# Attention with the scores of four row groups at once, the values in one run, and another order of the engines' work

**Profiler page.** One profiled execution on the slowest core, in us unless ns is written; L12 is line 12 of the kernel. 1 busy time (PEld: TensorE's weight loads), 2 busy tenths in 40 slices (PEclk: granted clock), 3 DMA queues, 4 the chain that ended last, 5 costly groups with the idle time before them and its releaser, 6 DMA issues. The chain is left out here.

```text
span 32062.8 us, 711581 instructions
## 1 busy us (share of the span) xinstructions
PE 29580.6 (92%) x268504; PEld 13607.4 (42%) x268504; DVE 25143.7 (78%) x27502; ACT 24522.8 (76%) x26129; POOL 9712.9 (30%) x9868
## 2 busy tenths in 40 slices
PE   8888888999989989998998999899899889989999
PEld 5555555543333433443333344344344334433333
DVE  7777777789979988997997999799799889952102
ACT  7777777789979988997997999799799889941010
POOL 0000000034434434443443444344344444421000
PEclk9999999999999999999999999999999999999999
DMA  1111111189989999998999999899899999999757
GB/s 28 26 26 26 25 26 26 25 154 175 175 165 175 175 170 171 175 176 164 174 176 169 171 176 176 163 175 175 164 175 175 174 166 175 176 274 326 227 186 246
DMA packets 2326266, 4890.58 MB, mean 153 GB/s; under 512 B 632624, under 2 KB 764720, under 8 KB 2322608
## 3 DMA queue, kind: packets, MB, share of 16 engines
q0 software_dynamic: 1224320, 3655.97, 63.8%
q1 hardware_dynamic: 945328, 923.48, 10.7%
q10 hardware_dynamic: 154112, 270.62, 2.3%
HBM read 746.01 MB, written 497.03 MB: 39 GB/s over the span
## 5 line engine op out<-in xcount | busy, mean ns | idle before, releaser
L879 PE MATMUL surf_ps<-surf_u,surf_matf 64*64 64x512 f32 x184960 | 20206.0, 595 | 1608.5 <-ACT surf_Cc L926 503.2
L879 PEld LDWEIGHTS surf_ps<-surf_u,surf_matf 64*64 64x64 f32 x184960 | 8439.8, 134 | 13375.5 <-issue 13242.7
L983 POOL DMA_DIRECT2D surf_u<-surf_ds x4080 | 3478.3, 1163 | 3694.7 <-DVE surf_ds L1046 3332.7
L967 POOL DMA_DIRECT2D surf_p2q<-surf_p2q x1360 | 1984.5, 1459 | 7496.4 <-DVE surf_Hc L1062 7476.3
L1187 PE MATMUL conv_ps<-conv_rows,conv_w 128*96 128x512 f32 x8256 | 3556.0, 593 | 165.6 <-DVE conv_rows L1208 113.2
L1053 DVE SCALAR_TENSOR_TENSOR surf_rH<-surf_Hc,surf_dt_ab,surf_rH 128x1024 f32<-128x1024 f32 x1360 | 1746.6, 1284 | 1964.1 <-ACT surf_rH L909 1597.0
L961 POOL DMA_DIRECT2D surf_Hc<-surf_m x1360 | 1707.8, 1256 | 3457.1 <-DMA surf_Hc<-surf_Ha 2951.5
L934 ACT ACTIVATE surf_p2q<-surf_pq 128x2048 f32<-128x2048 f32 x1360 | 2592.3, 1906 | 152.5 <-DVE surf_pq L1018 148.5
L976 POOL DMA_DIRECT2D surf_nK<-surf_B x1360 | 1333.8, 981 | 4236.0 <-ACT surf_B L938 4039.7
L971 POOL DMA_DIRECT2D surf_Hc<-surf_Ha x1360 | 2408.2, 1771 | 0.9 <-DMA surf_nK<-surf_B 0.9
L1187 PEld LDWEIGHTS conv_ps<-conv_rows,conv_w 128*96 128x96 f32 x8256 | 1344.9, 163 | 2376.8 <-issue 2367.3
(11 more groups left out here) (92 smaller groups left out, 43227.6 us busy)
## 6 DMA issues: line engine op xcount, KB each, us to landing
surf_p2q<-surf_p2q POOLq DMA_DIRECT2D x1360, 512.0 KB, 10.6
surf_Hc<-surf_Ha POOLq DMA_DIRECT2D x1360, 512.0 KB, 12.3
surf_nK<-surf_B POOLq DMA_DIRECT2D x1360, 512.0 KB, 11.6
surf_Hc<-surf_m POOLq DMA_DIRECT2D x1360, 512.0 KB, 9.0
surf_u<-surf_ds POOLq DMA_DIRECT2D x1360, 256.0 KB, 5.3
surf_u<-surf_ds POOLq DMA_DIRECT2D x2720, 128.0 KB, 7.6
conv_rows<-hidden SPq DMA_DIRECT2D x688, 256.0 KB, 3.9
hidden<-conv_outs ACTq DMA_DIRECT2D x688, 192.0 KB, 4.5
```

The source lines that it names most:

```text
L879: mm = pe.matmul(ps[out, t, :], matf[rows, mat, :], u[rows, k, t, off + 2:off + 2 + W], start=(i == 0), stop=(i == len(taps) - 1))
L967: pool.dma_start(buf("p2", par), buf("q2", par), accum_op=ALU.add).then_inc(g_sum, 16)
L983: pool.dma_start(u[rows, k, t, 2:W + 2].rearrange("p a w -> p (a w)"), ds[found, t, :], accum_op=ALU.add).then_inc(u_added, 16)
```

**Old kernel.**

| what | us |
|---|---|
| median of 3 executions | 32072.46 (32072.08 to 32109.36) |
| the profiled execution, its time | 32064.44 |
| the profiled execution, its span | 32062.8 |
| PE busy over the span | 29580.6 (92%) |
| DVE busy over the span | 25143.7 (78%) |
| ACT busy over the span | 24522.8 (76%) |

**Task.**

```python
# --- layer 0 (x: B, 16, H, W), 2 heads of 8 channels, windows of 8x8 = 64 pixels
x = x + depthwise_conv3x3(x, pos_w) + pos_b
shortcut = xt = tokens(x)
y = xt @ color1.T * alpha1 + beta1
win = windows(y)                                   # (windows, 64, 16)
q, k, v = heads(win @ qkv_w.T + qkv_b);  q = q * hd ** (-0.5)
attn = softmax(einsum('bhnd,bhmd->bhnm', q, k), axis=-1)
out = einsum('bhnm,bhmd->bhnd', attn, v) @ proj_w.T + proj_b
x = shortcut + unwindows(out)
h1 = gelu((x @ color2.T * alpha2 + beta2) @ fc1_w.T + fc1_b)
x = x + (h1 @ fc2_w.T + fc2_b)
# --- layer 1: ten steps of a curvature flow with Sobel derivatives
# --- layers 2 and 3: two 3x3 convolutions each, relu between them, plus the layer's input
```

**Change tried.** The 16 score matmuls of a run now cover four row groups and half the windows instead of two row groups and all windows; the score tile, the exponentials' tile and the maxima are laid out for that, and VectorE's and ScalarE's operations on them keep their size. The values of all four column groups are made in one run of 64 matmuls instead of two runs of 32. The order of the work in each engine's slot is another, and the waits that guard shared buffers follow it. The last bias is added ahead of time to the bias of the projection and taken back out of the bias of fc1, and VectorE's last sum writes the output rows directly, without `y_sb` and ScalarE's copy.

```diff
-        pr = sb("pr", [P, RG, WC * HEADS, N])
-        mx = sb("mx", [P, RG, WC * HEADS])
+        pr = sb("pr", [P, 2, RG, WC // 2 * HEADS, N])
+        mx = sb("mx", [P, 2, RG, WC // 2 * HEADS])
...
-        y_sb = sb("y", [P, T])
...
-        ps_s = [psum(f"s{k}", [P, WC, P]) for k in range(2)]
+        ps_s = psum("s", [P, RG, WC // 2, P])
...
-        TURNS = [(1, 0), (0, 0), (0, 1), (1, 1), (3, 1), (2, 1), (3, 0), (2, 0)]
...
+        TURNS = [(2, 0), (1, 0), (0, 0), (1, 1), (3, 0), (3, 1), (2, 1), (0, 1)]
...
-                sp.wait_ge(row_copied, (k + 1) * 2)
+                sp.wait_ge(y_done, (k + 1) * 2)
...
-            def scores(i, par, p):
...
-                if p == 0:
+            def scores(i, par, half):
...
+                if half == 0:
                     pe.wait_ge(q_split, i + 1)
                     pe.wait_ge(k_split, i + 1)
-                    wait(pe, sub_done[2], i)
-                    wait(pe, sub_done[3], i)
+                    wait(pe, sub_done[1][0], i)
+                    wait(pe, sub_done[1][1], i)
                 else:
-                    pe.wait_ge(sub_done[0], i + 1)
-                    pe.wait_ge(sub_done[1], i + 1)
-                for w in range(WC):
-                    for rg in (2 * p, 2 * p + 1):
-                        mm = pe.matmul(ps_s[rg % 2][:, w, :],
-                                       qx[32 * rg:32 * rg + 32, par, w].rearrange("p r n -> p (r n)"),
-                                       kx[32 * rg:32 * rg + 32, par, :, w * N:(w + 1) * N], start=True, stop=True)
-                mm.then_inc(s_made[p], 1)
+                    pe.wait_ge(sub_done[0][0], i + 1)
+                    pe.wait_ge(sub_done[0][1], i + 1)
+                for w in range(WC // 2):
+                    k = half * (WC // 2) + w
+                    for rg in range(RG):
+                        mm = pe.matmul(ps_s[:, rg, w, :],
+                                       qx[32 * rg:32 * rg + 32, par, k].rearrange("p r n -> p (r n)"),
+                                       kx[32 * rg:32 * rg + 32, par, :, k * N:(k + 1) * N], start=True, stop=True)
+                mm.then_inc(s_made[half], 1)
...
-                pe.wait_ge(exp_done[rg], i + 1)
+                pe.wait_ge(exp_done[half][rg // 2], i + 1)
                 wait(pe, t_copied, turned(i, rg, half))
                 for w in range(WC // 2):
-                    a = 2 * (w + half * (WC // 2))
-                    mm = pe.transpose(ps_t[:, w, :], pr[:, rg, a:a + 2, :].rearrange("p h m -> p (h m)"), ident[:, :])
+                    mm = pe.transpose(ps_t[:, w, :], pr[:, half, rg, 2 * w:2 * w + 2, :].rearrange("p h m -> p (h m)"), ident[:, :])
...
-            def values(i, par, p):
...
-                pe.wait_ge(t_copied, i * 8 + (p * 4 + 4))
-                if p == 0:
-                    pe.wait_ge(v_split, i + 1)
-                    wait(pe, o_done, i)
+            def values(i, par):
...
+                pe.wait_ge(t_copied, i * 8 + 8)
+                pe.wait_ge(v_split, i + 1)
+                wait(pe, o_done, i)
                 for w in range(WC):
                     for r in range(2):
-                        for rg in (2 * p, 2 * p + 1):
+                        for rg in range(RG):
                             mm = pe.matmul(ps_o[32 * rg:32 * rg + 32, w * N:(w + 1) * N],
                                            vx[:, par, r, w, rg].rearrange("p a h d -> p (a h d)"),
                                            pt[:, par, rg, w, r * N:(r + 1) * N], start=(r == 0), stop=(r == 1))
-                mm.then_inc(pv_made[p], 1)
+                mm.then_inc(pv_made, 1)
...
-                    after(pe, (k_split, i + 2), (y_done, i - 1))
-                    after(pe, (v_split, i + 1))
+                    after(pe, (y_done, i - 1), (k_split, i + 2))
+                    after(pe, (q_split, i + 2))
...
-                after(pe, (x2_done, i - 2), (q_split, i - 1))
+                after(pe, (x2_done, i - 2), (v_split, i - 1))
...
-                after(pe, (y_done, i - 3), (rec_made, i - 2), (k_split, i - 1))
+                pe.wait_ge(conv_step, (i + 1) * STEPS_OF_CONV)
+                after(pe, (rec_made, i - 2), (k_split, i - 1))
...
-                after(pe, (q_split, i + 1), (x2_done, i - 1))
+                after(pe, (gelu_done[1], i - 2), (q_split, i))
...
-                after(pe, (rec_made, i + 1))
+                after(pe, (k_split, i + 3), (rec_made, i + 1))
...
-                after(pe, (gelu_done[1], i - 1), (v_split, i))
+                after(pe, (v_split, i + 1), (gelu_done[1], i - 1))
...
             def slot(i, turn4):
...
-                value(i - 1, o)
+                query(i, par)
+                fc2(i - 3, o)
+                turn(i - 1, 3, 0)
+                fc1(i - 2, par, 0)
+                scores(i, par, 0)
+                turn(i - 1, 3, 1)
+                fc1(i - 2, par, 1)
                 turn(i - 1, 2, 1)
-                scores(i, par, 0)
-                fc1(i - 2, par, 0)
-                values(i - 1, o, 0)
-                turn(i - 1, 3, 0)
-                fc1(i - 2, par, 1)
-                turn(i - 1, 2, 0)
+                turn(i - 1, 0, 1)
                 scores(i, par, 1)
+                value(i, par)
                 sums(i - 1, o)
+                values(i - 1, o)
+                turn(i, 2, 0)
+                project(i - 1)
                 turn(i, 1, 0)
-                values(i - 1, o, 1)
                 turn(i, 0, 0)
-                project(i - 1)
-                turn(i, 0, 1)
-                fc2(i - 2, par)
+                key(i + 1, o)
                 turn(i, 1, 1)
-                query(i + 1, o)
-                turn(i, 3, 1)
-                key(i + 1, o)
             every_slot(pe, slot)
...
-            def exps(i, rg):
...
-                act.wait_ge(sub_done[rg], i + 1)
-                act.activation(pr[:, rg].rearrange("p a m -> p (a m)"), pr[:, rg].rearrange("p a m -> p (a m)"),
-                               ACT.Exp).then_inc(exp_done[rg], 1)
+            def exps(i, half, p):
...
+                act.wait_ge(sub_done[half][p], i + 1)
+                pair = pr[:, half, 2 * p:2 * p + 2].rearrange("p g a m -> p (g a m)")
+                act.activation(pair, pair, ACT.Exp).then_inc(exp_done[half][p], 1)
...
-                               ACT.Gelu, bias=b_fc1[:, 0:1]).then_inc(gelu_done[p], 1)
...
-            def to_rows(i, turn4):
...
-                half, side = turn4 // 2, turn4 % 2
-                if side == 0:
-                    wait(act, out_stored[half], (i - turn4) * (4 * WR))
-                act.wait_ge(y_done, i + 1)
-                act.activation(out_rows[:, half, :, side * CW:(side + 1) * CW].rearrange("p y (w x) -> p w y x", x=WS),
-                               y_sb[:, :].rearrange("p (w y x) -> p w y x", y=WS, x=WS), ACT.Copy).then_inc(row_copied, 1)
+                               ACT.Gelu, bias=b_hid[:, 0:1]).then_inc(gelu_done[p], 1)
...
             def slot(i, turn4):
...
-                exps(i - 1, 2)
-                move_t(i - 1, o, 0, 1)
-                move_t(i - 1, o, 1, 1)
-                split_q(i, par)
                 move_t(i - 1, o, 3, 1)
-                split_k(i, par)
                 move_t(i - 1, o, 2, 1)
-                split_v(i - 1, o)
-                gelu(i - 2, par, 0)
-                to_rows(i - 3, (turn4 - 3) % 4)
-                move_t(i - 1, o, 3, 0)
                 gelu(i - 2, par, 1)
                 act.preload_act_table_set("natural_log_exp_and_others")
-                move_t(i - 1, o, 2, 0)
-                exps(i, 1)
-                exps(i, 0)
+                move_t(i - 1, o, 0, 1)
+                exps(i, 0, 1)
+                exps(i, 0, 0)
+                reciprocals(i - 1)
+                split_v(i, par)
+                move_t(i, par, 2, 0)
+                exps(i, 1, 0)
                 move_t(i, par, 1, 0)
-                reciprocals(i - 1)
-                exps(i, 3)
+                exps(i, 1, 1)
                 move_t(i, par, 0, 0)
+                split_k(i + 1, o)
+                move_t(i, par, 1, 1)
+                split_q(i + 1, o)
+                move_t(i, par, 3, 0)
+                gelu(i - 1, o, 0)
             every_slot(act, slot)
...
+            dve.tensor_tensor(b_hid[:, :], b_fc1[:, :], ps_mm[:, 0, 5:6], ALU.subtract)
+            dve.scalar_tensor_tensor(out=b_out[:, :], in0=ps_mm[:, 0, 4:5], scalar=b_proj, in1=b_fc2,
+                                     op0=ALU.add, op1=ALU.add).then_inc(w_ready, 1)
...
-            def top(i, rg):
...
-                dve.wait_ge(s_made[rg // 2], i + 1)
-                sc = ps_s[rg % 2][:, :, :].rearrange("p w (h m) -> p (w h) m", h=HEADS)
-                dve.tensor_reduce(mx[:, rg, :], sc, AX.X, ALU.max).then_inc(max_done[rg], 1)
+            def top(i, half, p):
...
+                dve.wait_ge(s_made[half], i + 1)
```

(105 more changed lines are left out.)

**After the run.** New time over old: 0.9848, so faster.

The changed kernel took 31597.22 us (median, 31577.59 to 31607.12) against 32076.55 us before; the ratio is 0.9848, with a 95% interval of 0.9831 to 0.9865. The profiled execution took 31605.34 us, its span is 31603.7 us. The difference lies in the attention stage: the first matmul of the next stage starts at 6070.2 us instead of 6540.1 us, 470 us earlier.

A forecast was written before the change was run, and what follows sets the result against it. TensorE was taken to bound the attention stage's steady slots; about 2.4 us less TensorE work per slot, half given back, left 1.3 us times 256 slots, 330 us, from 32072 to about 31740 us, range 31330 to 32130.

The forecast's parts named there:

- TensorE sets the pace in the steady slots.: Attention stage, slots of 22.9 us: TensorE was taken as the limit, busy 896 of 1000 us, VectorE and ScalarE 735 each.
- The values gain most, 3.96 to 2.5 us, the scores less, 4.1 to 3.2 us.: TensorE's value and score runs: streaming four groups was to take about 2.4 us off TensorE per slot.
- Half the gain is given back, so 1.3 us per slot.: Attention slots: close-behind VectorE and ScalarE, single buffers and new order cost half; 256 slots times 1.3 us is 330 us.
- The loop's turn I leave as it is.: One slot in four, where TensorE's loop turns and matmuls stand 3.00 us behind instruction issue: no change was forecast.
- The other side: Attention stage: weight loads bind four-group runs, TensorE waits 0.8 us more per slot, 32280 us; slower by over 0.2%: chance 0.17.

**Why the prediction was right, and where it was wrong.**

The kernel was forecast at 31740 us, in a range of 31330 to 32130, and took 31597; the direction, the range and the order of the gain were right. The way there was not: the largest term was one that the prediction set to zero. That the forecast came so near was luck.

**Main cause.** Of the 470 us that the attention stage lost, about 407 us (60 turns of 6.78 us) went in the one slot in four in which TensorE's loop turns; that slot fell from 32.24 to 25.46 us, the others from 22.95 to 22.69. Before, TensorE stood still twice at the turn, in a typical one for 2.1 and, two matmul records later, 2.6 us, and then ran, in 32 of 44 turns, at half of full speed (1.2 GHz) for some 13 us, so that a score run took 3.79 us instead of 2.05 and a value run 3.63 instead of 1.98. After the change it stands still once, for 2.7 us on average, and in 33 of 47 turns the clock does not fall behind that. On average over the turns, stalls take 4.9 us and slower matmuls 4.7 us of the slot before, and 2.7 and 0.9 us after.

Shown is that the second stall can go without any of the change's work: nine unused matmuls placed ahead of the loop of the old kernel, which run once, removed it and took the kernel from 32115 to 31759 us, about 70% of the gain of the whole change, with the stage 304 us shorter. Four groups are not needed for a single stall either: the changed kernel with its matmuls back in pairs of groups has one at each turn as well. Of the eight kernels timed here only the old one, as it stood, had two.

Not shown is why the change took the second stall away, nor where the last 1.8 us per turn come from, between the old kernel with the nine matmuls (27.25 us) and the changed one (25.46). The place by a count of instructions is not the rule: 55 unused matmuls gave the changed kernel's loop the place that it has in the old kernel by that count, and neither the second stall nor a loss by the ratios came (0.9848 both). What follows the turn may count, and two runs speak for it without showing it, because unused matmuls moved the loop at the same time. The old kernel with its loop closed ahead of the projection, and 17 such matmuls, ended its attention stage 355 us earlier, some 50 us more than with nine of them alone. The changed kernel with its loop closed ahead of the short value matmuls, and 30 of them, had a ratio of 0.9867 and a slot with the turn of 27.43 us.

The Trainium skill, page "Runtime: NRT & Kernel Launch", section "Instruction fetch mechanics", says that instructions are fetched in blocks of 256, and that a taken branch whose target is not in the two blocks at hand has to wait for a fetch of the target's block. The traces agree as far as a stall in instruction issue, of 1.8 to 3.3 us, stands at the loop's turn in every kernel here; the place of the target was not seen directly.

**"TensorE sets the pace in the steady slots."** Right for the kernel before, where it waited only 1.3 of 22.9 us; but with 2 us of its work taken out (the values in one run, below) the slot became longer, so the other engines were close behind. In the changed one TensorE is busy 791 of 1000 us, VectorE 797 and ScalarE 777.

**"The values gain most, 3.96 to 2.5 us, the scores less, 4.1 to 3.2 us."** Undersized. Values went to 1.97 us and scores to 2 x 1.17 us, 3.75 us in all instead of 2.4, the score runs with their four times wider weight loads too. The Trainium skill, page "TensorEngine Tiling (Array Packing)", section "Theoretical Speedup", gives up to 2 times for a dimension of 64 or less and up to 4 times for one of 32 or less. Going from two groups to four gave 1.75 and 2.0 times here, in line with the factor of up to 2 between them. With both put back to pairs of groups in the changed kernel it took 32599 us, 1002 us more.

**"Half the gain is given back, so 1.3 us per slot."** This is the step that failed in the steady slots (half of the 2.4 us would be 1.2, and the forecast 31765 us). In slots without a turn TensorE's busy time fell by 3.1 us on average, from 21.5 to 18.4, and the slots by 0.26 us: over 90% was given back. Two of the three gained 0.7 us on average; in them TensorE's waits rose from 1.3 to 4.3 us, for the subtraction of the scores (1.35 us), the copies of the transposes (2 x 0.69 us) and four smaller ones. The third, just ahead of the slot with the turn, became longer, from 22.9 to 23.5 us each time, as a stretch of it ran at a lower clock (0.69 between 3042.9 and 3048.4 us). Why it is always this slot stays open.

**"The loop's turn I leave as it is."** This failed too, and with 6.8 us per turn it outweighed the former. The two errors cancelled.

**The other side: "no gain from four groups, and an order that waits more, 32280 us."** The first half did not happen. The second did: with the new order and pairs of groups the kernel is 1.5% slower than the old one (32599 against 32115 us). The new order pays only together with the four groups. Four groups for the values alone do not pay in the old order either: with the values of four groups in one run, and two unused matmuls ahead of the loop, it took 32168 us, 0.16% slower, as TensorE waited 0.62 and 1.27 us for ScalarE and VectorE and then ran the sums in 3.28 us instead of 1.92; the stage's mean granted clock was 0.87 instead of 0.94. Four groups for the scores in the old order, and ScalarE's row copy (0.62 us per slot) on its own, were not tested.

**What to carry to other kernels.**

Before crediting a change with its gain, compare slots with and without the loop's turn, in the old kernel too: here nine unused matmuls ahead of the old kernel's loop were worth 1% and cost two lines of code. An edit of the code can move this, in later stages as well. Work taken from TensorE ahead of a wait bought little here where another engine ended that wait, and where the waits grew and the granted clock fell the kernel lost.

**What the runs showed of the hardware that I had not expected.**

- A turn of TensorE's loop of 1,176 matmul records and as many weight loads came with a stall in instruction issue of 1.8 to 3.3 us in every kernel; with a second one, and the lower clock behind them, the slot was 9.3 us longer than its neighbours in the kernel before.
- In the kernel before, idle times of 2.1 and 2.6 us were followed by a granted clock of 0.51 between 1656 and 1670 us. At this turn that cost more than the stalls, 5.7 us by the durations of value, transposes, scores, fc1 and values; on average over the turns the slower matmuls cost 4.7 us and the stalls 4.9. After one and the same stall of 2.0 us the clock fell at some turns and not at others. Idle times of 0.62 and 1.27 us in one slot were followed by 0.63 between 3009 and 3013 us in the kernel with one run of values.
- With the old kernel's loop closed at another point of the attention stage, and 17 unused matmuls ahead of it, the next stage, unchanged, became 176 us longer (21969 against 21793 us).
